# Embedding lookups of a DLRM tower: one table moved from gathers to one-hot products, fewer row buffers, and ScalarE making some one-hots

## What was changed

- Feature 18 (1,250 rows) is an eleventh table in SBUF. In supertiles 0 to 2 it is looked up by one-hots, in two halves of 256 samples: after the lookups, and after the products of tile 1. In the last supertile it is still gathered. So the gathers are 16 for each tile and 17 in the last supertile: 260 in all.
- The row buffers are three instead of four; tile 3 uses buffer 0. GpSimd waits for the transposes of the tile that was in the buffer before, four features at a time.
- The last chunk of each of the ten full tables is made on ScalarE in two passes, |row - id| and then relu(1 - that).
- The first table is loaded and split in two halves; the weights of the first layer are loaded after all tables are split, as their space serves as staging.
- The last layer has the hidden values as its stationary operand and one output column, so the result lies on 128 partitions.

```diff
+HALF = 18
+COLD = [f for f in range(NF) if f not in HOT and f != HALF] + [HALF]
+TABLES = HOT + [HALF]
+ROWS_IN = [0, 1, 2, 0]
...
-        rows = [sb(f"rows{t}", [P, NC, P]) for t in range(ST)]
+        rows = [sb(f"rows{i}", [P, NC, P]) for i in range(max(ROWS_IN) + 1)]
...
# sync, first supertile
+                    load_table(sp, NH)
                     load_weights()          # now begins with: sp.wait_ge(lo_ready, splits(NH))
...
# gpsimd, for each tile k = (n, t)
-                if n:
-                    pool.wait_ge(transposed[t], NG * n)
-                for f in range(NC):
+                final = n == NS - 1
+                n0, t0 = max([(m, u) for m in range(NS) for u in range(ST) if ROWS_IN[u] == ROWS_IN[t] and (m, u) < (n, t)],
+                             default=(-1, 0))
+                for f in range(NC if final else NC - 1):
+                    g = f // TG
+                    if f % TG == 0 and n0 >= 0 and g < groups(n0 == NS - 1):
+                        pool.wait_ge(transposed[t0], NGX * n0 + g + 1)
                     pool.indirect_dma_start(
-                        out=rows[t][:, f, :], ...
+                        out=rows[ROWS_IN[t]][:, f, :], ...
...
# vector: one-hots of the half table
+            def half_onehots(n, c, pairs):
+                dve.wait_ge(half_ids_ready, 16 * (n + 1))
+                for j in pairs:
+                    if c == 0 and j < NO:
+                        dve.wait_ge(onehot_used, NCH * n + NCH - NO + j + 1)
+                    elif j >= NO:
+                        dve.wait_ge(half_onehot_used, halves(n, c) + 2 * (j - NO + 1))
+                    elif j == 0:
+                        dve.wait_ge(half_onehot_used, halves(n, c))
+                    for b in range(2):
+                        k = 2 * j + b
+                        row = row_number[0:CR, KINDS.index(CHUNKS[NH]), k:k + 1]
+                        dve.tensor_scalar(onehot[:, j % NO, 2 * P * b:2 * P * b + 2 * P],
+                                          half_ids[0:CR, 2 * P * c:2 * P * c + 2 * P], row, None, ALU.is_equal)\
+                           .then_inc(half_onehot_ready, 1)
...
                     for c in chunks(h):
+                        k = c - FROM[h]
+                        if k == by_scalar(h):
+                            continue
...
# scalar: the last chunk of a full table
+            def one_hot(n, h):
+                k = by_scalar(h)
+                c = FROM[h] + k
+                to = onehot[:, c % NO, :]
+                row = row_number[0:CR, KINDS.index(CHUNKS[h]), k:k + 1]
+                act.wait_ge(hot_ids_ready[h % NI], 16 * (ids_uses(n, h) + 1))
+                act.wait_ge(onehot_used, NCH * n + c - NO + 1)
+                act.activation(to, hot_ids[h % NI][0:CR, :], ACT.Abs, bias=row, scale=-1.0).then_inc(distance_ready, 1)
+                act.wait_ge(distance_ready, NH * n + h + 1)
+                act.activation(to, to, ACT.Relu, bias=1.0, scale=-1.0).then_inc(act_onehot_ready, 1)
...
             def supertile(n, first=False, final=False):
+                one_hot(n, 0)
                 ...
                 for h in range(NH):
                     ...                     # copy of table h's rows out of PSUM
+                    if h + 1 < NH:
+                        one_hot(n, h + 1)
+                if not final:
+                    half_out(n, 0)
...
# tensor: the half table
+            def half_lookup(n, c, first):
                 ...
+                for k in range(NX):
+                    j, b = k // 2, k % 2
+                    pe.wait_ge(half_onehot_ready, halves(n, c) + k + 1)
+                    of = onehot[:, j % NO, 2 * P * b:2 * P * b + 2 * P]
+                    pe.matmul(ps_hot[0][:, 0:2 * P], table_hi[:, FROM[NH] + k, :], of, start=(k == 0), stop=False)
+                    pe.matmul(ps_hot[0][:, 0:2 * P], table_lo[:, FROM[NH] + k, :], of, start=False, stop=(k == NX - 1))\
+                      .then_inc(half_onehot_used, 1)
...
             def supertile(n, first=False, final=False):
                 lookups(n, first)
+                if not final:
+                    half_lookup(n, 0, first)
...
+                    products(n, t, 1, first, final)
+                    if not final and t == 1:
+                        half_lookup(n, 1, first)
```

More of the change, by code:

```diff
@@ L25 @@
 HOT = [f for f in range(NF) if TABLE_ROWS[f] == 1000] + [26, 20]
-COLD = [f for f in range(NF) if f not in HOT]
+HALF = 18
+COLD = [f for f in range(NF) if f not in HOT and f != HALF] + [HALF]
 SLOTS = COLD + HOT
 NH, NC = len(HOT), len(COLD)
+TABLES = HOT + [HALF]
+NT = len(TABLES)
 CR = 125
-CHUNKS = [TABLE_ROWS[f] // CR for f in HOT]
-FROM = [sum(CHUNKS[:h]) for h in range(NH + 1)]
+CHUNKS = [TABLE_ROWS[f] // CR for f in TABLES]
+FROM = [sum(CHUNKS[:h]) for h in range(NT + 1)]
 NCH = FROM[NH]
+NX = CHUNKS[NH]
 CH = max(CHUNKS)
@@ L64 @@
 BACK = 3
-PART_ROWS = [TG * BACK, NC - TG * BACK]
+NGX = (NC - 1) // TG
+PART_ROWS = [TG * BACK, NC - 1 - TG * BACK]
+ROWS_IN = [0, 1, 2, 0]
 NI = 4
@@ L68, with by_scalar @@
 NB = 4
+def by_scalar(h):
+    return CHUNKS[h] - 1
+PLACE = [h % NB for h in range(NH)] + [3]
+BEFORE = [max([g for g in range(h) if PLACE[g] == PLACE[h]], default=-1) for h in range(NT)]
 LAG1 = 2
@@ L72 @@
 STORED = 16 * (4 + 2)
-assert ST == 4 and LAG1 < LAG2 < ST and NCH % NO == 0 and NH % 2 == 0
+assert ST == 4 and LAG1 < LAG2 < ST and NCH % NO == 0 and NH % 2 == 0 and NX == 10 and NGX == BACK + 1 == NG - 1
 def pair_rows():
@@ L127, in dlrm_tower @@
         h2 = sb("h2", [P, M2, P])
-        raw = sb("raw", [CR, CH * P])
-        y = [raw[0:1, P * i:P * i + P] for i in range(2)]
+        results = sb("results", [P, 2])
+        y = [results[:, i:i + 1] for i in range(2)]
         places = [dots[0][0:CR, :, :].rearrange("p i g -> p (i g)"), dots[1][0:CR, :, :].rearrange("p i g -> p (i g)"),
-                  w2[0:CR, :, :].rearrange("p c n -> p (c n)"), raw[:, :]]
-        staging = [places[h % NB][:, 0:CHUNKS[h] * P].rearrange("p (c d) -> p c d", d=P) for h in range(NH)]
+                  w2[0:CR, :, :].rearrange("p c n -> p (c n)"), w1[0:CR, :, :].rearrange("p c n -> p (c n)")]
+        staging = [places[PLACE[h]][:, 0:CHUNKS[h] * P].rearrange("p (c d) -> p c d", d=P) for h in range(NT)]
         scratch = [nc.dram_tensor(f"dots_scratch{i}", (SR, P), fp32, kind="Internal").ap() for i in range(2)]
@@ L153, in dlrm_tower @@
         hot_ids_ready = [sem(f"hot_ids_ready{i}") for i in range(NI)]
-        raw_ready = [sem(f"raw_ready{h}") for h in range(NH)]
+        raw_ready = [sem(f"raw_ready{h}") for h in range(NT)]
+        first_ready = [sem(f"first_ready{part}") for part in range(2)]
         w1_ready = sem("w1_ready")
@@ L166, in dlrm_tower @@
         onehot_ready = sem("onehot_ready")
+        act_onehot_ready = sem("act_onehot_ready")
+        distance_ready = sem("distance_ready")
         onehot_used = sem("onehot_used")
+        half_ids_ready = sem("half_ids_ready")
+        half_onehot_ready = sem("half_onehot_ready")
+        half_onehot_used = sem("half_onehot_used")
+        half_read = sem("half_read")
         hot_read = [sem(f"hot_read{i}") for i in range(2)]
@@ L211, in copy_products, with landed, groups, tr_pair @@
             return copy(dots[i][:, :, BS * k:BS * k + BS], of)
[L214 to L224, removed]
+        def landed(n, part, final):
+            return 16 * (PART_ROWS[part] * (n + 1) + (final and part == 1))
+        def groups(final):
+            return NG if final else NGX
+        def tr_pair(t, g, final):
+            return (groups(final) * t + g) % 2
+        def bank_uses(n, t, g, final):
+            return (NGX * ST // 2) * n + (groups(final) * t + g) // 2
+        def banks_through(n, t, pair, final):
+            return (NGX * ST // 2) * n + (groups(final) * (t + 1) + 1 - pair) // 2
         def hot_uses(n, h):
@@ L233, in chunks, with parts, part_of, splits @@
             return range(FROM[h], FROM[h + 1])
-        def in_table(table, h):
-            return table[:, FROM[h]:FROM[h + 1]]
+        def parts(h):
+            return 2 if h == 0 else 1
+        def part_of(h, part):
+            size = CHUNKS[h] // parts(h)
+            return size * part, size * (part + 1)
+        def splits(h, part=1):
+            return part + 1 if h == 0 else h + 2
+        def in_table(table, h, part):
+            a, b = part_of(h, part)
+            return table[:, FROM[h] + a:FROM[h] + b]
+        def by_vector(n, h):
+            return (NCH - NH) * n + FROM[h + 1] - (h + 1)
+        def halves(n, c):
+            return NX * (2 * n + c)
         def behind(n, t, lag):
@@ L279, in load_hot_ids, with load_half_ids @@
                   .then_inc(hot_ids_ready[h % NI], 16)
+            def load_half_ids(n):
+                ids = x["hot_ids"][NH:NH + 1, bass.ds(n * (ST * P), ST * P)].rearrange("a s -> (a s)")
+                sp.dma_start(half_ids[:, :], ids.partition_broadcast(P)).then_inc(half_ids_ready, 16)
```

(127 more changed lines are left out.)

24 lines of the change are left out of this document (14 added, 10 removed).

## The program it belongs to

```python
# ids: 2048 x 27, one table of 128-wide float32 rows per feature
e = jnp.stack([tbl_f[ids[:, f]] for f in range(27)], axis=1)      # 2048 x 27 x 128
dot = jnp.einsum('bnd,bmd->bnm', e, e)
z = dot.reshape(B, 27 * 27)[:, pairs_below_the_diagonal]          # 2048 x 351
h = jnp.concatenate([z, dense_ctx], axis=1)                       # 2048 x 367
h = jnp.maximum(h @ W_top1 + b_top1, 0.0)                         # 512
h = jnp.maximum(h @ W_top2 + b_top2, 0.0)                         # 256
y = h @ W_top3                                                    # 2048 x 1
```

## Where the time went without the edit

| | value |
|---|---|
| time, median of three | 680.29 us |
| the profiled execution's own time | 679.94 us |
| its span | 678.1 us |
| TensorE matmul, busy | 425.7 us, 63% |
| TensorE weight load, busy | 352.9 us, 52% |
| VectorE, busy | 205.3 us, 30% |
| ScalarE, busy | 118.2 us, 17% |
| GpSimd, busy | 267.4 us, 39% |
| chain that ended last | PE 58%, issue 35%, DVE 4%, DMA 2% |

### One profiled run, no edit

How to read it: one execution, slowest core, us unless ns; L and a number is a source line. 1 busy time by engine, 2 the same in 40 slices (tenths; PEclk the granted TensorE clock), 3 DMA queues, 4 the chain that set the end, 5 groups by cost and what they waited for, 6 DMA issues and landing times.

```text
span 678.1 us, 9654 instructions
## 1 busy us (share of the span) xinstructions
PE 425.7 (63%) x3696; PEld 352.9 (52%) x3696; DVE 205.3 (30%) x422; ACT 118.2 (17%) x188; POOL 267.4 (39%) x280
## 2 busy tenths in 40 slices
PE   1888210535382899463636349983637364999997
PEld 1666100324271688362625238872626253889986
DVE  2995000101010697010101029920100010993220
ACT  3442000101020223010101002320101010323332
POOL 6878777173717000727171710035454554000000
PEclk9999555566575799766666669995858575999999
DMA  8881111132222250122121213101313131510321
GB/s 237 204 226 54 51 54 53 26 85 55 69 50 65 44 103 1 48 42 77 36 79 38 78 35 94 32 24 43 76 40 76 40 79 36 102 40 2 57 45 34
DMA packets 70797, 44.60 MB, mean 66 GB/s; under 512 B 53138, under 2 KB 59666, under 8 KB 70756
## 3 DMA queue, kind: packets, MB, share of 16 engines
q1 hardware_dynamic: 60136, 24.89, 17.0%
q0 software_dynamic: 8704, 17.84, 9.8%
q10 hardware_dynamic: 1916, 1.28, 0.7%
HBM read 38.11 MB, written 5.87 MB: 65 GB/s over the span
## 4 chain that ended last, share of the span: by engine, by line
PE 58%; issue 35%; DVE 4%; DMA 2%; ACT 1%; ACTq 0%; SPq 0%; DVEq 0%
PE ps_hot L570 10%; PE ps_hot L542 10%; PE ps_hot L544 10%; PE ps_dot L570 9%; PE ps_h L582 6%; PE ps_tr L554 5%; PE ps_h L604 3%; DVE onehot L388 3%; PE ps_h L625 2%; DMA dots<-in_tbl 1%; DMA dots_scratch<-dots 1%; DMA zT<-dots_scratch 0%; DVE table_lo L375 0%; ACT eT L463 0%; ACTq L257 0%
## 5 line engine op out<-in xcount | busy, mean ns | idle before, releaser
L366 POOL DMA_INDIRECT rows<-in_tbl,cold_ids x272 | 266.5, 980 | 300.6 <-PE ps_tr L554 218.5
L388 DVE TENSOR_SCALAR onehot<-hot_ids,row_number 125x512 fp32r<-125x512 int32 x336 | 148.8, 486 | 6.2 <-PE ps_hot L544 5.2
L542 PE MATMUL ps_hot<-onehot,table_hi 125*128 125x512 f32 x336 | 134.0, 399 | 21.0 <-DVE onehot L388 16.4
L570 PE MATMUL ps_hot<-eT 128*64 128x54 f32 x1024 | 71.1, 240 | 118.9 <-issue 116.4
L544 PE MATMUL ps_hot<-onehot,table_lo 125*128 125x512 f32 x336 | 132.6, 395 | 0.0
L570 PEld LDWEIGHTS ps_hot<-eT 128*64 128x64 f32 x1024 | 52.3, 149 | 133.2 <-issue 129.5
L570 PE MATMUL ps_dot<-eT 128*64 128x54 f32 x1024 | 67.2, 285 | 85.4 <-issue 85.4
L570 PEld LDWEIGHTS ps_dot<-eT 128*64 128x64 f32 x1024 | 58.1, 198 | 98.1 <-issue 98.1
L542 PEld LDWEIGHTS ps_hot<-onehot,table_hi 125*128 125x128 f32 x336 | 64.1, 191 | 38.4 <-issue 18.8
L544 PEld LDWEIGHTS ps_hot<-onehot,table_lo 125*128 125x128 f32 x336 | 64.2, 191 | 13.2
L211 DVE COPY dots<-ps_hot 128x432 f32<-128x432 f32 x16 | 9.7, 608 | 196.0 <-remote 185.7
(11 more groups left out here) (34 smaller groups left out, 93.7 us busy)
## 6 DMA issues: line engine op xcount, KB each, us to landing
hot_ids<-in_hot_ids SPq DMA_DIRECT2D x40, 256.0 KB
dots_scratch<-dots SPq DMA_DIRECT2D x62, 87.8 KB
rows<-in_tbl,cold_ids POOLq DMA_INDIRECT x272
zT<-dots_scratch SPq DMA_DIRECT2D x47, 58.5 KB
dots<-in_tbl SPq DMA_DIRECT2D x3, 448.0 KB
dots<-in_tbl SPq DMA_DIRECT2D x2, 560.0 KB
w<-in_tbl SPq DMA_DIRECT2D x2, 448.0 KB
w<-in_w SPq DMA_DIRECT2D x1, 512.0 KB
```

The costliest lines, as they stand in the source:

```text
L366: pool.indirect_dma_start(out=rows[t][:, f, :], out_offset=None, in_=x["cold"][f][:, :], in_offset=bass.IndirectOffsetOnAxis(ap=cold_ids[: ...
L388: dve.tensor_scalar(onehot[:, c % NO, :], hot_ids[h % NI][0:CR, :], row, None, ALU.is_equal).then_inc(onehot_ready, 1)
L542: pe.matmul(ps_hot[h % 2][:, :], table_hi[:, c, :], onehot[:, c % NO, :], start=(c == FROM[h]), stop=False)
L570: last = pe.matmul(banks[k][SC * c:SC * c + SC, WN * g:WN * g + WN], own[:, column0(t):column0(t) + SC], e, start=True, stop=True)
```

## A guess before measuring

Outside the lookups TensorE sets the end, its instruction stream starved while GpSimd gathers. 680 - 139 (moved gathers) + 21 (half lookups) + 12 (longer lookups) + 10 (spilled gathers, later weights, low clock) = 584 us, between 552 and 622.

## On the chip

The change makes the kernel slower: 762.38 us as the median of twelve executions (736.05 to 769.27) against 680.34 us (677.61 to 685.31).

A forecast was written before the change was run, and what follows sets the result against it.

The forecast's parts named there:

- The step that carried the gain: Supertile change: gathers of tiles 1 and 2 run under the lookups, about 114 remain beside products, removing 111 x 1.25 = 139 us.
- a price per gather: Tile phases: each gather costs TensorE 1.3 us in one window and 1.2 in another, say 1.25 us.
- the prediction's 47: Kernel before: all but about 47 of 272 gathers fall into tile phases, 225.
- The strongest opposing way of the prediction: Lookups: a gather costs TensorE its 1.25 us there too, 139 us not won, about 723 us; slower had chance 0.03.
- The share of ScalarE: Lookups: ScalarE taking ten of 84 one-hots softens their growth, its two passes late behind its copy; net growth 12 us.
- a growth of the lookups by gathers: Lookups under gathers: 84 chunks take 45 us instead of 40 or so; net 4 us in three supertiles, 12 us.
- 21 us for the half lookups: Eleventh table: ten more 512-column chunks for each of three supertiles, about 7 us each with their waits, 21 us added.

## Looking back

### Why the prediction was wrong

The prediction was 584 us, between 552 and 622, with 0.96 for faster. The kernel took 762 us in the median of all executions, and 736 to 743 in those compared with the kernel before, 8.5% more than it. The direction failed at a part that the prediction did not price, the size at the gathers.

**The main cause was not in the sum: the form of the result's store.** The change turns the last layer so that each tile's 128 results lie on 128 partitions, and stores them as 128 single floats instead of one row of 512 bytes, 16 times in the kernel. Put alone into the kernel before, this made 739.1 us of the 685.6 that the kernel before took beside it (ratio 1.080, where the whole change has 1.085). With the result of the changed kernel stored as a row again, its 736 to 743 us fell to 677 by one execution, 1% below the kernel before; three others took 704 to 708, still below the changed kernel's shortest. So the store accounts for the loss, and what is left without it is small, not the gain that was forecast. With the layer turned but only one store at the end, the time was that of before (681.75 us, ratio 0.999). The mechanism in the trace: behind such a store, one or two of the sync engine's next stores of the products take up to 6.95 us to issue instead of about 0.6, on another queue than the one the floats went out on; the pairs for layer 1 and the ids of the next lookups come behind them. With the scattered store alone in the kernel before, the three supertiles with gathers grew by 14.5 us together and the last, which had none, from 101 to 144 us; that the gathers hide it, as TensorE stands still there anyway, is the likely reading. Of those 42.8 us, 13.4 are not waits but TensorE's own work made slower, at a mean granted clock of 0.91 in the lookups and 0.80 behind them where it was 1.00. The Trainium skill's "DMA: Bandwidth & Descriptors", section "Issuing engines are not separate DMA queues", says that DMAs started by different engines run on the same 16 DMA engines and interleave; the trace agrees: the sync queue's unchanged 60,136 packets took 22.3% of the engines' time instead of 17.0%. The Trainium skill's "DMA: Bandwidth & Descriptors", section "Rules for kernel authors", says of loads into a row on one partition or a tile on 128 partitions, for the same bytes, that the second makes many small descriptors and that the faster one is to be found by trial; here, for stores, the row wins by 55 us. Why a store of 512 bytes in all holds the others for some 6 us is open: no run here took the size of the pieces, their neighbourhood in DRAM and their number apart.

**The step that carried the gain was wrong: "the gathers of tiles 1 and 2 run under the lookups".** The prediction counted 225 gathers beside products before and 114 after, and took the difference for a gain of 139 us. GpSimd may start the next tile 0 once tile 3's features are transposed, but the transposes stand at the head of tile 3, before its 128 products. The gathers of tiles 1 and 2 wait for nothing further, so 48 come in one burst of 60 us (126 to 186 us), and as TensorE nearly stops while gathers run (busy 17.70 of the 72 us from 126 to 198), it has not left the products when the burst ends. The later lookups have no gather beside them, as before. What was taken for a price per gather was a stop, and a stopped engine doesn't reach the stage in which the gathers were meant to be cheap. By the counts in the traces, 37 gathers had been issued when the first lookups ended, at 60 us (the prediction's 47 are all of GpSimd's instructions up to 62 us), and 235 came after; in the changed kernel 42 by 68 us and 218 after. By the prediction's own price that is 17 gathers' worth, about 21 us by this estimate, not 139. With the row store and all one-hots on VectorE, the part of the change that is left measured 2.4%, some 16 us.

**Gathers under the lookups are not free either.** With GpSimd made to hold 32 gathers back until the lookups of the next supertile, they stretched the lookups from 47 to 76.7 us, 0.9 us each, and the kernel took 702 and 710 us where it had taken 736 to 743. So the move that the prediction wanted is worth about 30 us, and only with a wait that the change does not have. The strongest opposing way of the prediction, that a gather costs its price beside lookups too, was right in kind. It was set aside on the first lookups, where TensorE was busy 43.10 of 50 us with 33 instructions of GpSimd beside it; VectorE's issue gap of some 1.08 us after every eight one-hots in the same stretch was probably the same starvation.

**The share of ScalarE was taken for a help, and brought none.** The prediction let it soften a growth of the lookups by gathers that were not there. Without gathers TensorE is the limit of the lookups, 0.45 us per chunk (37.7 us for 84, with next to no idle time), so taking ten chunks off VectorE wins nothing, and each of the ten comes late by 0.39 us behind ScalarE's copy and two passes of 0.73 and 0.64 us. With the row store, dropping it took the kernel from 677 us (one execution) to 667; with the scattered store, dropping it left the time as it was (739.18 us). So the wait is shown, and its 10 us in the whole kernel are not clear of noise.

**The eleventh table and the last supertile** were priced at 21 us for the half lookups. In the trace of the changed kernel a half takes 2.4 and 2.5 us without waits, so some 15 us for the six. With the row store and all one-hots on VectorE, the rest of the change gives 667.45 us, 2.4% faster than before (interval 1.8 to 3.0%). By the traces that is 25.6 us gained in supertile 0, 2.6 in the two middle ones together, and 18.1 lost in the last, which now has 17 gathers beside its products where it had none. Fewer gathers and half lookups were not run apart.

### What to carry to other kernels

Price every store in the diff, however few its bytes: 16 stores of 512 bytes, cut into single floats, cost 55 us, much of it through another engine's queue; keep a result in a row, or collect it and store it once. Before moving work under another stage, ask what releases it and whether the engine that it starves can get to that stage at all while it runs. A second engine for a share of the work helped nothing here, as the first was not the limit, and its chunks came late.

### What was not expected of the hardware

Gathers issued by GpSimd, 1.25 us apart, held back not TensorE alone: with 32 of them beside the lookups (the kernel with these gathers held back), TensorE, VectorE and ScalarE all show "issue" gaps and 54 of 168 matmuls passed in 41 us. What they are short of is not named by the trace; the instruction queue moved only 32 to 33 packets in the whole kernel (0.52 to 0.54 MB), before and after. And the hold-up behind a scattered store falls on one or two issues of another engine's queue: in one tile a store took 6.65 us to issue and the next in line 0.49; in another two in a row took 2.35 and 3.81 us.
